# Expert tiles of 128 slots instead of 256, with down weights fetched for each tile from the input

**Profile.** One profiled execution on the slowest core, in us unless ns is written; L12 is line 12 of the kernel. 1 busy time (PEld: TensorE's weight loads), 2 busy tenths in 40 slices (PEclk: granted clock), 3 DMA queues, 4 the chain that ended last, 5 costly groups with the idle time before them and its releaser, 6 DMA issues.

```text
span 949.8 us, 17790 instructions
## 1 busy us (share of the span) xinstructions
PE 812.3 (86%) x5518; PEld 458.1 (48%) x5518; DVE 559.6 (59%) x1212; ACT 510.4 (54%) x1010; POOL 374.5 (39%) x500
## 2 busy tenths in 40 slices
PE   4649999999999997999999999877998199999900
PEld 4423344344344443444444443234776199999900
DVE  3269777677777785777787877039302034444356
ACT  0200667676676664777666677754442055556512
POOL 2200243222243334343336252220577545555555
PEclk9955799999899998899999999997996599999965
DMA  5161322431010311010311000042111212222172
GB/s 102 51 168 52 99 69 86 145 108 52 1 36 19 119 52 53 2 35 19 119 51 52 3 1 1 2 149 52 37 54 52 73 44 71 69 71 63 48 186 79
DMA packets 59888, 60.41 MB, mean 64 GB/s; under 512 B 9440, under 2 KB 53995, under 8 KB 57378
## 3 DMA queue, kind: packets, MB, share of 16 engines
q1 hardware_dynamic: 52866, 49.84, 18.3%
q0 software_dynamic: 4544, 8.47, 2.8%
q10 hardware_dynamic: 2400, 1.11, 0.6%
HBM read 36.87 MB, written 22.95 MB: 63 GB/s over the span
## 4 chain that ended last, share of the span: by engine, by line
PE 78%; issue 5%; DMA 5%; DVE 4%; ACT 4%; SPq 2%; POOL 1%; ACTq 0%; POOLq 0%; DVEq 0%
PE bank L1190 15%; PE bank L1123 14%; PE bank L1174 14%; PE bank L1323 7%; PE bank L1340 7%; PE bank L1126 3%; PE bank L1260 3%; PE bank L1268 3%; ACT probs L956 3%; DMA QK<-qk_parts 3%; PE bank L1098 2%; PE bank L1200 1%; PE bank L1305 1%; PE bank L1315 1%; DMA probs<-in_kb 1%
## 5 line engine op out<-in xcount | busy, mean ns | idle before, releaser
L1446 DVE TENSOR_REDUCE rowmax<-bank 128x1 f32<-128x512 f32 (+3 forms) x608 | 366.2, 657 | 122.3 <-PE bank L1126 85.9
L956 ACT ACTIVATE probs<-bank 128x512 f32<-128x512 f32 (+1 forms) x608 | 330.4, 576 | 160.3 <-PE bank L1174 153.5
L1123 PE MATMUL bank<-QK 72*128 72x512 bf16 (+3 forms) x768 | 229.9, 351 | 19.6 <-DMA QK<-qk_parts 19.6
L1174 PE MATMUL bank<-QK 75*128 75x512 bf16 (+3 forms) x768 | 225.4, 341 | 14.1 <-ACT probs L956 6.5
L1190 PE MATMUL bank<-probs,vg 128*32 128x512 f32 (+3 forms) x1536 | 168.5, 511 | 2.6 <-POOL probs L830 2.4
L1174 PEld LDWEIGHTS bank<-QK 75*128 75x128 bf16 x768 | 68.1, 99 | 176.5 <-ACT probs L956 138.7
L830 POOL TENSOR_SCALAR_AFFINE_SELECT probs<-probs 128x512 f32<-128x512 f32 x128 | 81.2, 635 | 172.5 <-ACT probs L956 159.6
L1123 PEld LDWEIGHTS bank<-QK 72*128 72x128 bf16 x768 | 76.1, 102 | 94.2 <-DVE rowmax L1446 50.1
L882 POOL DMA_INDIRECT routed_results<-QK x78 | 76.7, 983 | 79.9 <-DVE QK L1663 66.7
L1126 PE MATMUL bank<-maskb,identb 128*128 128x128 bf16 x512 | 104.8, 232 | 0.0
L874 POOL DMA_INDIRECT routed_rows<-QK,row_at x64 | 61.7, 964 | 46.1 <-DVE QK L1519 26.9
(11 more groups left out here) (187 smaller groups left out, 779.0 us busy)
## 6 DMA issues: line engine op xcount, KB each, us to landing
QK<-qk_parts SPq DMA_DIRECT2D x96, 192.0 KB
qk_parts<-parts SPq DMA_DIRECT2D x16, 384.0 KB, 2.6
routed_rows<-empty_row SPq DMA_DIRECT2D x13, 390.0 KB, 4.3
QK<-routed_rows SPq DMA_DIRECT2D x39, 130.0 KB, 2.2
QK<-routed_results SPq DMA_DIRECT2D x16, 256.0 KB, 5.3
QK<-in_up_w SPq DMA_DIRECT2D x1, 2048.0 KB, 9.4
v_all<-in_down_w SPq DMA_DIRECT2D x8, 256.0 KB, 6.1
out<-QK SPq DMA_DIRECT2D x8, 256.0 KB, 2.3
```

What stands on the lines that cost most here:

```text
L956: act.activation(pr4[:, u % PR, h:h + pack(w), 0:w], exp_bank[XBANK[nx][0]][:, 0:w * pack(w)].rearrange("p (h t) -> p h t", h=pack(w)), AC ...
L1123: m = mm(bank[:, w * n:w * n + w], QS4[0:KA, q % NG, h0 + n, P * i:P * i + P], KS4[0:KA, q % NG, h0 + n, c0:c0 + w], start=True, stop=not ...
L1174: m = mm(exp_bank[bank][:, w * n:w * n + w], KS4[0:KB, q, h + n, P * j:P * j + P], QS4[0:KB, q, h + n, t0:t0 + w], start=True, stop=True)
L1446: dve.tensor_reduce(rowmax[:, q % 2, h0:h0 + nh, i, c0 // CH], row_bank[RBANK[NR * (q % NG) + f][0]][:, 0:w * nh].rearrange("p (h s) -> p ...
```

**Old kernel.**

| | before |
|---|---|
| median of 3 runs | 950.49 us |
| profiled execution | 951.56 us |
| its span | 949.8 us |
| TensorE busy | 812.3 us (86%) |
| VectorE busy | 559.6 us (59%) |
| ScalarE busy | 510.4 us (54%) |
| GpSimd busy | 374.5 us (39%) |
| mean granted TensorE clock | 0.904 |

**Computes.**

```python
x = x + ga * attn(layernorm(x) * (1 + ca) + sa)      # B, T, D = 4, 1024, 128
xf = (layernorm(x) * (1 + cb) + sb).reshape(-1, 128)
scores = sigmoid(xf @ gate_w + bias)                 # 8 experts
top_scores, top_idx = top_k(scores, 2)
w = scatter(top_idx, top_scores / (sum(top_scores) + 1e-6))
hact = gelu(einsum('th,ehi->tei', xf, up_w) + up_b)  # i = 512
eo = einsum('tei,eih->teh', hact, down_w) + down_b
combined = einsum('teh,te->th', eo * 0.1, w)
shared = (gelu(xf @ sw_up + sb_up) @ sw_down + sb_down) * 0.1
out = shared + combined
x = x + gb * out / (max(abs(out), axis=-1) + 1e-6)
```

**Modification.** Tiles have 128 slots, so there are 71. SyncE fetches the down weights of each tile from the input into one of six buffers, right behind the tile's rows; the resident down weights and VectorE's copy of them are gone. The copy of the transposed rows moves from ScalarE to VectorE. The prefill of the row table takes 12 transfers for 71 tiles.

```diff
-SLOTS = 256
+SLOTS = 128
 ST = SLOTS // P
 MOST = B * T // SLOTS
 NS = 2 * MOST + E - 1
...
-        dr = vg_flat[:, 2 * I:4 * I].rearrange("p (s c h) -> p s c h", s=2, c=IT)
+        dr = qk[:, rows_end - SCHUNK * I:rows_end].rearrange("p (s c h) -> p s c h", s=SCHUNK, c=IT)
...
-            sp.wait_ge(vg_done, NG * B)
-            for e in range(E):
-                sp.dma_start(dw[:, e, :, :], down_w[e, :, :].rearrange("(c p) h -> p c h", p=P)).then_inc(ffn_loaded, 16)
             sp.wait_ge(rows_sent, 16 * 2 * NT)
+            sp.wait_ge(table_done, 1)
...
                 sp.dma_start(slot_rows[:, k, :, :],
                              rd[:, bass.ds(SCHUNK * j + k, 1), :, :].rearrange("p n t d -> p (n t) d"))\
                   .then_inc(slot_rows_loaded[k], 16)
+                e = sp.value_load(expert_of[0:1, bass.ds(SCHUNK * j + k, 1)], min_val=0, max_val=E - 1)
+                if not isinstance(j, int) or j > 0:
+                    sp.wait_ge(slot_down, SCHUNK * (j - 1) + k + 1 + 2)
+                sp.dma_start(dr[:, k, :, :], down_w[bass.ds(e, 1), :, :].rearrange("n (c p) h -> p (n c) h", p=P))\
+                  .then_inc(down_loaded[k], 16)
...
-            def take(j, k):
-                act.wait_ge(slotT_filled, SCHUNK * j + k + 1)
-                act.activation(slotT[:, k % 2, :], ps[6 + k % 2][:, 0:SLOTS], ACT.Copy).then_inc(slotT_copied, 1)
...
-                pe.wait_ge(down_copied, SCHUNK * j + k + 1)
+                pe.wait_ge(down_loaded[k], 16 * (j + 1))
...
-            def copy_down(j, k):
-                e = dve.value_load(expert_of[0:1, bass.ds(SCHUNK * j + k, 1)], min_val=0, max_val=E - 1)
-                dve.tensor_copy(dr[:, k % 2, :, :].rearrange("p c h -> p (c h)"),
-                                dw[:, bass.ds(e, 1), :, :].rearrange("p n c h -> p (n c h)")).then_inc(down_copied, 1)
+            def take(j, k):
+                dve.wait_ge(slotT_filled, SCHUNK * j + k + 1)
+                dve.tensor_copy(slotT[:, k % 2, :], ps[6 + k % 2][:, 0:SLOTS]).then_inc(slotT_copied, 1)
...
             def step(j, k, peeled):
+                more = not peeled or k + 3 < NS % SCHUNK
+                if more:
+                    e = dve.value_load(expert_of[0:1, bass.ds(SCHUNK * j + k + 3, 1)], min_val=0, max_val=E - 1)
                 dve.wait_ge(slot_down, SCHUNK * j + k + 1 + 2)
                 if not isinstance(j, int) or j > 0:
                     dve.wait_ge(results_sent[k], 16 * ST * j)
-                for t in range(ST):
-                    last = dve.tensor_scalar(slot_out[:, k, t, :], ps[4 + k % 2][:, P * t:P * t + P],
-                                             slot_rows[:, k, t, W_COL:W_COL + 1], None, ALU.mult)
-                last.then_inc(slot_weighted, 1)
-                if not peeled or k + 2 < NS % SCHUNK:
-                    copy_down(j, k + 2)
-                if not peeled or k + 3 < NS % SCHUNK:
-                    copy_up(j, k + 3)
+                dve.tensor_scalar(slot_out[:, k, 0, :], ps[4 + k % 2][:, 0:P],
+                                  slot_rows[:, k, 0, W_COL:W_COL + 1], None, ALU.mult).then_inc(slot_weighted, 1)
+                if more:
+                    copy_up(j, k + 3, e)
+                    take(j, k + 3)
```

More of the change, by code:

```diff
@@ L92 @@
 PREFILL_ROWS = 6
-PREFILL_AT = [(q, u, 0) for q in range(NG) for u in (2, 5, 8, 10)][:NS * ST // PREFILL_ROWS]
+PREFILLS = -(-NS * ST // PREFILL_ROWS)
+PREFILL_AT = [(q, u, 0) for q in range(NG) for u in (2, 5, 8, 10)][:PREFILLS]
 CHORE_UNITS = (0, 1, 4, 5, 6, 7, 8)
@@ L409, in adaln_block @@
         picked = wk[:, 0:4 * NT].rearrange("p (a n) -> p a n", a=4)
-        filled = wq[:, 0:E * MOST].rearrange("p (e k) -> p e k", e=E)
-        past = ones16[0:1, 0:2 * NS * E].bitcast(F32).rearrange("p (k e) -> p k e", k=NS)
+        filled = rest[:, :, :].rearrange("p a t -> p (a t)")[:, 0:E * MOST].rearrange("p (e k) -> p e k", e=E)
+        past = o_sb[0:1, :, :].rearrange("p a t -> p (a t)")[:, 0:NS * E].rearrange("p (k e) -> p k e", k=NS)
         amax_inv = rs2
-        dw = v_all[:, :, :].rearrange("p (e c) h -> p e c h", e=E)
         wT = rest[0:NE, :, :]
@@ L525, in adaln_block @@
         up_copied = sem("up_copied")
-        down_copied = sem("down_copied")
+        down_loaded = [sem(f"down_loaded{k}") for k in range(SCHUNK)]
         slot_gelu = sem("slot_gelu")
@@ L626, in prefill @@
             def prefill(n):
-                rows = P * PREFILL_ROWS
-                sp.dma_start(routed_dram[rows * n:rows * (n + 1), :].rearrange("(n p) d -> p n d", p=P),
-                             empty_row[:, :].unsqueeze(1).broadcast_to([P, PREFILL_ROWS, F32_ROW]))\
+                first, end = PREFILL_ROWS * n, min(PREFILL_ROWS * (n + 1), NS * ST)
+                sp.dma_start(routed_dram[P * first:P * end, :].rearrange("(n p) d -> p n d", p=P),
+                             empty_row[:, :].unsqueeze(1).broadcast_to([P, end - first, F32_ROW]))\
                   .then_inc(prefilled, 16)
@@ L1045, in gelus @@
                                    bias=ubr[:, k % SCHUNK, m:m + 1]).then_inc(slot_gelu, 1)
-            take(0, 0)
-            take(0, 1)
             gelus(0, 0)
             def step(j, k, peeled):
-                if not peeled or k + 2 < NS % SCHUNK:
-                    take(j, k + 2)
                 if not peeled or k + 1 < NS % SCHUNK:
@@ L1340, in step @@
                         last = mm(ps[4 + k % 2][:, P * t:P * t + P], hact[:, k % 2, m, P * t:P * t + P],
-                                  dr[:, k % 2, m, :], start=(m == 0), stop=(m == IT - 1))
+                                  dr[:, k, m, :], start=(m == 0), stop=(m == IT - 1))
                 last.then_inc(slot_down, 1)
@@ L1629, in _, with copy_up @@
             dve.tensor_scalar(expert_of[:, :], expert_f[:, :], float(E - 1), None, ALU.min).then_inc(table_done, 1)
-            def copy_up(j, k):
-                e = dve.value_load(expert_of[0:1, bass.ds(SCHUNK * j + k, 1)], min_val=0, max_val=E - 1)
+            def copy_up(j, k, e=None):
+                if e is None:
+                    e = dve.value_load(expert_of[0:1, bass.ds(SCHUNK * j + k, 1)], min_val=0, max_val=E - 1)
                 dve.tensor_copy(ubr[:, k % SCHUNK, :], ub[:, bass.ds(e, 1), :].rearrange("p n d -> p (n d)"))
@@ L1636, in copy_up @@
                     .then_inc(up_copied, 1)
-            def copy_down(j, k):
-                e = dve.value_load(expert_of[0:1, bass.ds(SCHUNK * j + k, 1)], min_val=0, max_val=E - 1)
-                dve.tensor_copy(dr[:, k % 2, :, :].rearrange("p c h -> p (c h)"),
-                                dw[:, bass.ds(e, 1), :, :].rearrange("p n c h -> p (n c h)")).then_inc(down_copied, 1)
+            def take(j, k):
+                dve.wait_ge(slotT_filled, SCHUNK * j + k + 1)
+                dve.tensor_copy(slotT[:, k % 2, :], ps[6 + k % 2][:, 0:SLOTS]).then_inc(slotT_copied, 1)
             dve.wait_ge(table_done, 1)
             dve.wait_ge(bias_loaded, 16 * 9)
-            dve.wait_ge(ffn_loaded, 16 * (1 + E))
+            dve.wait_ge(ffn_loaded, 16)
             copy_up(0, 0)
-            copy_down(0, 0)
             copy_up(0, 1)
-            copy_down(0, 1)
             for c in range(NC):
@@ L1654, in _ @@
                 dve.tensor_tensor(a, ps[2 + c % 2][:, :], a, ALU.add).then_inc(acc_started, 1)
+            take(0, 0)
+            take(0, 1)
             dve.wait_ge(slot_up, IT)
             copy_up(0, 2)
+            take(0, 2)
             def step(j, k, peeled):
+                more = not peeled or k + 3 < NS % SCHUNK
+                if more:
+                    e = dve.value_load(expert_of[0:1, bass.ds(SCHUNK * j + k + 3, 1)], min_val=0, max_val=E - 1)
                 dve.wait_ge(slot_down, SCHUNK * j + k + 1 + 2)
```

**Estimate beforehand.** The prediction took the ring's latency to bound the expert stage: (7.8 + 1.87) / 4 = 2.42 us a tile, 71 tiles 172 us, 26 us more than before, start and end cancelling but for 1 us; 975 us, range 948 to 1005 us.

**After the run.** The edit cost 1.8% of the run time.

The kernel after took 966.86 us (median of 4 runs, 965.24 to 968.4) beside 950.89 us before (4 runs): ratio 1.0176, 95% interval 1.0138 to 1.0214, so 16 us slower. 975 us were predicted, with a range of 948 to 1005 us.

The account below looks back on a forecast made before the run.

Parts of the forecast that it names:

- TensorE alone would gain about 13 us: Expert stage: 71 tiles at 1.87 us of TensorE work, 132.5 us in place of 145.5 us, a gain of 13 us.
- VectorE and ScalarE fit into 1.9 us a tile: Expert stage: VectorE loses a weight copy and one scaling, ScalarE a copy; both seem to fit, with little slack.
- the latency does not halve with the tile, and binds: Ring of six tiles: scaling, send, landing and row load keep their latency, so four periods must cover it and one tile's work.
- 7.8 us: Ring of six tiles: predicted latency from down product to reloaded rows, 6.5 us of listed steps plus 1.3 us estimated.
- 0.98 us of the send: Ring of six tiles: time of sending a tile's results, added ahead of 2.1 us until they land.
- The allowance of 1.3 us: Ring of six tiles: estimate for semaphores, issuing and queueing behind 256 KB of down weights for each tile.
- The period of 2.42 us: Expert stage: predicted time for each 128-slot tile, (7.8 + 1.87) / 4; 71 tiles make 172 us, 26 us more.
- The 6.1 us to land: Down weights' loads: such loads took 6.1 us to land, cited for queueing within the 1.3 us estimate.
- start and end would cancel but for 1 us: Stage's start and kernel's end: six ring-free tiles that wait for weights and one smaller send cancel but for 1 us.
- the first tiles wait for their weights: Start of the expert stage: the first six tiles are free of the ring but wait for their down weights.
- The other side: Ring of six tiles: overlapping transfers keep latency under 5.6 us, TensorE limits at 1.87 us a tile, about 938 us; faster: chance 0.13.

**Why the prediction was right, and where its sum was off.**

The kernel became slower because the latency around the ring of six tile buffers became the limit of the expert stage. TensorE's work for a tile fell from 3.73 to 1.9 us, but the way from the end of a tile's down product over the result write to the landed rows of the tile six later took 7.02 us in one turn of the chain that ended last. Four tile periods must cover this way and the work of the tile behind the wait, 2.39 us: 2.35 us a tile in that turn, and 2.28 us over 36 tiles. 71 tiles at 2.28 us are 162 us, against 39 x 3.73 = 145.5 us before. The run that shows it: with eight buffers in place of six (for rows, results and weights), and nothing else changed, a tile took 1.93 us over the same 36 tiles, the stage 142.5 us in place of 166.5 us, and the kernel 939.78 us.

- That TensorE alone would gain about 13 us (71 tiles at 1.87 us in place of 145.5 us) was right as a price of its work: 0.11 + 0.89 + 0.89 us for a tile in the chain. In the kernel after this gain is hidden under the wait for rows.
- That VectorE and ScalarE fit into 1.9 us a tile was right: with eight buffers all engines kept that pace. So did SyncE, which now issues two loads and reads the expert's number for each tile. The prediction did not price SyncE's steps, about 1.9 us a tile; in four turns of the chain they stand between the landing of results and the row load. As a limit of pace they are ruled out by the run with eight buffers, and the run with a quarter of the weights' bytes had the same steps and took 2.07 us a tile.
- That the latency does not halve with the tile, and binds, was right in kind. Its size, 7.8 us, was the term that missed. The prediction added 0.98 us of the send and 2.1 us until the results land; but the trace counts the landing from the start of the send (in the kernel after, the send's instruction and the piece that ends with its landing both start at 818.47 us), so the 0.98 us stood in the sum twice. The allowance of 1.3 us for semaphores, issuing and traffic was a little small: in the eight turns from 808 us on results took 2.35 to 3.46 us in place of 2.1 us, rows 2.34 to 2.81 us in place of 2.2 us, and in the turn of 7.02 us some 0.3 us are semaphores and issue. With the first of these mended the sum is 6.8 us, close to the 7.02 us.
- The period of 2.42 us was therefore 0.14 us too long, which over 71 tiles is 10 us; the predicted 975 us came out as 966.86 us. That it came out so near is in part luck: with the send counted once, the same reckoning gives (6.8 + 1.87) / 4 = 2.17 us a tile and about 958 us, as much too low. The send counted twice made up for the small allowance and for the 2.39 us that TensorE needs, in place of 1.87 us, for a tile behind a wait.
- The 6.1 us to land, taken for the weights as a reason for the allowance, did not come where it can be read: with tiles of 256 slots and the fetch, 2.8 us is the median from the issue of 256 KB of weights to landing.
- That start and end would cancel but for 1 us was right: the stage beyond its tiles took 4.6 us (166.5 - 162) in place of 3.3 us, and the end was 1.4 us shorter. That the first tiles wait for their weights was not: no down product waited for them. What held up the first tiles were SyncE's steps to issue those loads, some 2.5 us: from the first row load to the first send of results it took 11.7 us, and 9.2 us with resident weights.
- The other side, a latency under 5.6 us that leaves TensorE the limit, did not come in this kernel; it nearly came when the weights' traffic was cut. With a quarter of each later tile's down weights fetched the two transfers of the ring took 4.07 us in the one turn where the chain shows them after 790 us, in place of 4.90 us in the turn of the kernel after that, like it, follows a pause of GpSimd; a tile took 2.07 us, and the kernel 952.12 us. With the down weights resident and copied by VectorE a tile took 2.05 us and the kernel 947.07 us. So with the fetch cut to a quarter the stage is 14.7 us shorter (151.8 in place of 166.5 us), and the loss needs the fetch as well as the small tile: the ring of six almost covers small tiles when the DMA engines are busy for 0.24 or 0.35 of their time, as in these two runs, and does not at 0.60. The fetch with tiles of 256 slots took 954.35 us, within the spread of before.

The result write alone took 2.1 us at the least and 2.3 us at the median in the kernel before, where the DMA engines were busy for 0.26 of their time. The Trainium skill's page "DMA: Bandwidth & Descriptors", section "Anatomy of one DMA — SWDGE (gpsimd) path", gives about 2.0 us fixed plus bytes / 436 GB/s, which is 2.15 us for 64 KB, an estimate. This trace agrees within 0.2 us at that share, and measures 2.35 to 3.46 us in the chain with the engines at 0.60. The Trainium skill's page "DMA: Bandwidth & Descriptors", section "Queues, rings and completion order", says that each engine takes turns between its queues a packet at a time. That is a way in which weights on one queue can lengthen the results on another, but no run here separates it from other causes.

What stays open: why tiles of 128 slots with less traffic take 2.05 to 2.07 us and not the 1.93 us of the ring of eight. TensorE is in the chain nearly throughout there, but its pieces are often longer: up products of 0.89 to 1.15 us and transposes of 0.11 to 0.33 us, where the ring of eight has 0.89 and 0.11 us with few exceptions. Single transfers are long in these runs too (with a quarter of the weights one turn near the start has 2.75 and 3.52 us), and no run shows why. What of the transfers' lengthening is waiting in a queue, and what is waiting elsewhere, stays open too.

**What to carry to other kernels.**

When a pipeline's unit of work is halved, count the latencies that do not halve: a ring needs enough buffers to keep the engine at work while a finished one is emptied and filled again, and with half the work in a unit the same wait needs more of them. Read that way as a whole from one chain, from the end of the work to its next start, rather than add rows whose times may overlap. New traffic that nobody waits for can still set the time, by lengthening the transfers that somebody does wait for. Two more buffers made the stage 24 us shorter here (166.5 to 142.5 us).

**What the runs showed of the hardware that was not expected.**

- The transfers grew longer well below full load: with the DMA engines at 0.60 of their time and 176 GB/s, a 64 KB indirect write in the chain took 2.35 to 3.46 us, where the median was 2.3 us (2.1 to 3.4 us) at 0.26 before; yet 201 GB/s at 0.69 were still to be had with more tiles in flight.
- In all six kernels GpSimd came late once, at the 50th result send of the stage, with either size of tile and either ring. In the kernel before that send stood 1.14 us behind the end of the 49th in place of 0.30 us (start us, us, instruction [idle before <-releaser]):

```profile
855.51 0.98 POOL L882 DMA_INDIRECT routed_results<-QK  x1 [1.55 <-DVE QK L1663]
857.64 0.99 POOL L882 DMA_INDIRECT routed_results<-QK  x1 [1.14 <-issue]
```

In the kernels with 128 slots it stood 2.4 to 2.5 us behind. With resident weights the chain passes there and has 2.10 us with no release that the profile shows:

```profile
859.75 0.98 POOL routed_results L884
...
860.84 2.10 issue
...
863.15 2.28 DMA routed_results<-QK
```

The same 2.10 us stand at 874.25 us in the chain of the kernel after and at 868.18 us with a quarter of the weights. With resident weights this is the only place after the first tiles where the chain leaves TensorE, while with eight buffers the chain stays on TensorE through the pause (the 50th send is at 855.04 us). So a ring without reserve pays for such a pause as well. What the pause is stays open.
